# Routing stage: tokens centred by the transposing matmuls, factors applied later, three pairs deep

### Which function is being tuned?

```python
# t: (32 batches, 1024 tokens, 128 channels), after the recurrent layer and attention
t = t + _L1_ffn_ref(_ln_t(t), gate_w, gate_b, weight1, weight2)

def _ln_t(v, eps=1e-5):
    m = mean(v, axis=-1)
    s = var(v, axis=-1)
    return (v - m) / sqrt(s + eps)

def _L1_ffn_ref(x, gate_w, gate_b, weight1, weight2):
    logits = einsum('bsd,ed->bse', x, gate_w) + gate_b
    probs = softmax(logits, axis=1)                  # over the 1024 tokens
    vals, idx = top_k(probs.transpose(0, 2, 1), 8)
    ...
    pooled = einsum('bked,bke->bed', gathered, topv)
    ...                                              # two matmuls per expert with gelu between
```

### What does the change do?

The transposing matmuls of x take `centre` = ident - mean in the place of the identity, so that what is evicted into `raw` is the token less its mean. ScalarE squares it, VectorE sums the squares, and GpSimd makes the factor as before. The logits come from x as it lies in SBUF, by blocks of 128 tokens, with the gate weights multiplied by `centre` once at the start; the result has tokens on partitions. VectorE multiplies it by the tokens' factors, TensorE turns it to experts on partitions, ScalarE adds the bias. The pooling matmuls read `raw`, and the transposed weights are multiplied by the factors while they are evicted. The copies of x into `xs` go. There are six `raw` buffers, and a pair passes through three iterations of the loop.

In the diff "..." stands for lines left out, most of them removed ones that are printed above; SyncE now loads only the constants.

```diff
     GONE = -3.0e38
     with ExitStack() as ctx:
         st = Store(nc, ctx)
         ident = st.sb("ident_r", [128, 128])
+        mean_w = st.sb("mean_r", [C, C])
+        centre = st.sb("centre", [C, C])
         gate_w = st.sb("gate_w", [C, E])
+        gate_c = st.sb("gate_c", [C, E])
         gate_b = st.sb("gate_b", [2 * E, 1])
-        xs = [st.sb(f"xs{p}", [C, L]) for p in range(2)]
         half_neg = st.sb("half_neg_r", [Q, NQ])
-        bn = st.sb("bn_r", [Q, NQ, 6])
-        mv = st.sb("mv_r", [Q, NQ, 2])
         ve = st.sb("ve", [Q, NQ])
...
+        ss = st.sb("ss", [Q, NQ])
+        rs = [st.sb(f"rs{p}", [Q, NQ, 2]) for p in range(3)]
+        raw = [st.sb(f"raw{p}", [Q, NQ, C]) for p in range(6)]
+        sq = st.sb("sq", [Q, NQ, C])
+        lt = st.sb("lt", [Q, NQ, 2 * E])
         lg = st.sb("lg", [2 * E, L])
         ex = st.sb("ex", [2 * E, L])
         wt = st.sb("wt", [2 * E, L])
@@ -1221,29 +1217,32 @@
         top = st.sb("top", [2 * E, TOPK])
         sml = st.sb("sml", [2 * E, 4])
         ps_t = [st.ps(f"ps_rt{i}", [128, 512]) for i in range(2)]
+        ps_l = [st.ps(f"ps_rl{i}", [128, 512]) for i in range(2)]
         ps_u = [st.ps(f"ps_ru{i}", [128, 512]) for i in range(2)]
-        ps_l = [st.ps(f"ps_rl{i}", [128, 512]) for i in range(2)]
         ps_v = st.ps("ps_rv", [128, 512])
         ps_w = st.ps("ps_rw", [128, 512])
...
+        def by_batch(ap):
+            return ap.rearrange("t (k q e) -> t k q e", q=2, e=E)
         with nc.Block() as block:
             @block.sync
             def _(sp):
-                for dst, name in ((ident, "c_ident"), (gate_w, "L1_ffn_gate_w"), (gate_b, "L1_ffn_gate_b")):
+                for dst, name in ((ident, "c_ident"), (mean_w, "c_mean"), (gate_w, "L1_ffn_gate_w"),
+                                  (gate_b, "L1_ffn_gate_b")):
                     sp.dma_start(dst[:], d[name]).then_inc(loaded, 16)
...
+            def pe_t1(pe, b):
                 for h in range(2):
-                    pe.wait_ge(ln_ready, 2 * b + 1 + h)
-                    if after(b):
-                        pe.wait_ge(lnt_ready, 2 * b - 1 + h)
+                    if b:
+                        pe.wait_ge(raw_ready, 2 * b - 1 + h)
                     for i in range(4):
...
+                        j = 4 * h + i
+                        last = nc.tensor.matmul(ps_t[h][:, i * C:(i + 1) * C], x_sb[:, b, j * Q:(j + 1) * Q],
+                                                centre[:], start=(i == 0), stop=True, skip_group_check=True)
+                    last.then_inc(t1_done, 1)
+            def pe_logits(pe, j):
+                if j:
+                    pe.wait_ge(lt_ready, 2 * j)
                 for h in range(2):
...
+                    for i in range(4):
+                        k = 4 * h + i
+                        for q in range(2):
+                            at = i * 2 * E + q * E
+                            last = nc.tensor.matmul(ps_l[h][:, at:at + E], x_sb[:, 2 * j + q, k * Q:(k + 1) * Q],
+                                                    gate_c[:], start=(i == 0 and q == 0), stop=True,
+                                                    skip_group_check=True)
+                    last.then_inc(lgt_done, 1)
+            def pe_turn(pe, j):
+                for h in range(2):
+                    pe.wait_ge(lt_ready, 2 * j + 1 + h)
+                    if j:
+                        pe.wait_ge(lg_ready, 2 * j - 1 + h)
+                    for i in range(4):
+                        last = nc.tensor.transpose(ps_u[h][:, i * Q:(i + 1) * Q], lt[:, 4 * h + i, :], ident[:])
+                    last.then_inc(tr_done, 1)
+            def pe_t3(pe, j, h):
                 if h == 0:
                     pe.wait_ge(wn_ready, j + 1)
-                if h or after(j):
+                if h or j:
                     pe.wait_ge(wnt_ready, 2 * j + h)
                 for i in range(4):
                     k = 4 * h + i
-                    last = nc.tensor.transpose(ps_v[:, i * Q:(i + 1) * Q], wn[jp][:, k * Q:(k + 1) * Q], ident[:])
+                    last = nc.tensor.transpose(ps_v[:, i * Q:(i + 1) * Q], wn[j % 2][:, k * Q:(k + 1) * Q], ident[:])
                 last.then_inc(t3_done, 1)
-            def pe_pool(pe, j, jp):
+            def pe_pool(pe, j):
                 pe.wait_ge(wnt_ready, 2 * j + 2)
-                if after(j):
+                if j:
                     pe.wait_ge(pooled_read, j)
                 for q in range(2):
                     for k in range(NQ):
-                        last = nc.tensor.matmul(ps_w[:, q * 128:(q + 1) * 128], ln[2 * jp + q][:, k, :],
-                                                wn_t[:, k, :], start=(k == 0 and q == 0), stop=(k == NQ - 1),
-                                                skip_group_check=True)
+                        last = nc.tensor.matmul(ps_w[:, q * E:(q + 1) * E], raw[(2 * j + q) % 6][:, k, :],
+                                                wn_t[:, k, q * E:(q + 1) * E], start=(k == 0 and q == 0),
+                                                stop=(k == NQ - 1), skip_group_check=True)
                 last.then_inc(pool_done, 1)
...
             @block.tensor
             def _(pe):
...
+                pe.wait_ge(loaded, 64)
+                pe.wait_ge(centre_ready, 1)
+                nc.tensor.matmul(ps_w[:, 0:E], centre[:], gate_w[:]).then_inc(gate_done, 1)
+                pe.wait_ge(gate_ready, 1)
+                for it in range(NP + 2):
+                    if it < NP:
+                        pe_t1(pe, 2 * it)
+                        pe_t1(pe, 2 * it + 1)
+                    if it >= 2:
+                        pe_t3(pe, it - 2, 0)
+                    if 1 <= it <= NP:
+                        pe_turn(pe, it - 1)
+                    if it >= 2:
+                        pe_t3(pe, it - 2, 1)
+                    if it < NP:
+                        pe_logits(pe, it)
+                    if it >= 2:
+                        pe_pool(pe, it - 2)
+            def dve_var(dve, b):
+                dve.wait_ge(sq_ready, b + 1)
+                if b:
+                    dve.wait_ge(ve_ready, b)
+                nc.vector.tensor_reduce(ss[:], sq[:], AX_X, ALU.add).then_inc(ss_ready, 1)
+                dve.wait_ge(ss_ready, b + 1)
+                if b:
+                    dve.wait_ge(rs_ready, b)
+                nc.vector.tensor_scalar(ve[:], ss[:], 1.0 / C, 1e-5, ALU.mult, ALU.add).then_inc(ve_ready, 1)
+            def dve_scale(dve, j):
+                dve.wait_ge(rs_ready, 2 * j + 2)
                 for h in range(2):
...
+                    dve.wait_ge(lgt_done, 2 * j + 1 + h)
+                    if j:
+                        dve.wait_ge(tr_done, 2 * j - 1 + h)
+                    nc.vector.tensor_tensor(lt[:, 4 * h:4 * h + 4, :].rearrange("t k (q e) -> t k q e", q=2),
+                                            by_batch(ps_l[h][:]), factor(j, h), ALU.mult).then_inc(lt_ready, 1)
             def dve_top(dve, j):
-                dve.wait_ge(lg_ready, j + 1)
+                dve.wait_ge(lg_ready, 2 * j + 2)
                 apart(dve, waits_apart)
                 nc.vector.max(top[:], lg[:]).then_inc(top_ready, 1)
                 dve.wait_ge(top_ready, j + 1)
-                if after(j):
+                if j:
                     dve.wait_ge(wn_ready, j)
                 apart(dve, waits_apart)
                 nc.vector.match_replace(wt[:], top[:], lg[:], GONE).then_inc(gone_ready, 1)
@@ -1388,116 +1379,97 @@
             def dve_weights(dve, j):
                 dve.wait_ge(ex_ready, j + 1)
                 dve.wait_ge(gone_ready, j + 1)
-                nc.vector.reciprocal(sml[:, 2:3], sml[:, 1:2]).then_inc(wt_ready, 1)
+                nc.vector.reciprocal(sml[:, 2:3], sml[:, 1:2]).then_inc(sum_ready, 1)
                 nc.vector.scalar_tensor_tensor(wt[:], wt[:], GONE, ex[:], ALU.is_equal, ALU.mult
                                                ).then_inc(wt_ready, 1)
+            def dve_wnt(dve, j, h):
+                dve.wait_ge(t3_done, 2 * j + 1 + h)
+                if h == 0 and j:
+                    dve.wait_ge(pool_done, j)
+                nc.vector.tensor_tensor(wn_t[:, 4 * h:4 * h + 4, :].rearrange("t k (q e) -> t k q e", q=2),
+                                        by_batch(ps_v[:]), factor(j, h), ALU.mult).then_inc(wnt_ready, 1)
             @block.vector
             def _(dve):
...
+                dve.wait_ge(loaded, 64)
+                nc.vector.tensor_tensor(centre[:], ident[:], mean_w[:], ALU.subtract).then_inc(centre_ready, 1)
+                dve.wait_ge(gate_done, 1)
+                nc.vector.tensor_copy(gate_c[:], ps_w[:, 0:E]).then_inc(gate_ready, 1)
+                for it in range(NP + 2):
+                    if 1 <= it <= NP:
+                        dve_scale(dve, it - 1)
+                    if it < NP:
+                        dve_var(dve, 2 * it)
+                    if it >= 2:
```

(184 more changed lines are left out.)

6 lines of the change are left out of this document (removed).

### What does the profiler show before the change?

The page is one execution under the profiler, slowest core; times in us unless marked ns, Lnnn a source line. Parts: engine busy times, 40 slices in busy tenths (PEclk is TensorE's granted clock), DMA queues, the critical chain, the costliest instruction groups (busy, mean ns, idle before and its releaser), DMA issues. The chain is left out here.

```text
span 3231.0 us, 152593 instructions
## 1 busy us (share of the span) xinstructions
PE 2869.7 (89%) x64189; PEld 2511.4 (78%) x64189; DVE 1894.5 (59%) x10481; ACT 2000.5 (62%) x6522; POOL 721.4 (22%) x1225
## 2 busy tenths in 40 slices
PE   0799999999999999999999999588888887777785
PEld 0699999999999999999999999377677775555331
DVE  6455555555555555555555555577878786666115
ACT  3577777777777777777777777255555454554100
POOL 0122322323223232232222322111111111121000
PEclk9999999999999999999999999799999998888657
DMA  6000000000000000000000000100000002221578
GB/s 234 3 5 5 5 5 5 5 5 5 5 5 5 5 5 5 5 5 5 5 5 5 5 5 5 41 27 27 30 31 27 27 14 80 82 82 66 208 241 316
DMA packets 68574, 132.76 MB, mean 41 GB/s; under 512 B 24976, under 2 KB 30544, under 8 KB 67760
## 3 DMA queue, kind: packets, MB, share of 16 engines
q1 hardware_dynamic: 55264, 103.52, 8.9%
q10 hardware_dynamic: 10320, 11.09, 1.1%
q0 software_dynamic: 2304, 8.39, 0.6%
HBM read 79.44 MB, written 26.35 MB: 33 GB/s over the span
## 5 line engine op out<-in xcount | busy, mean ns | idle before, releaser
L574 DVE CUSTOM_DVE_ANT_1 h_parts<-ps_ta,h_parts 128x64 f16<-128x64 f32 x1024 | 230.2, 225 | 660.9 <-ACT ps_ta L494 659.8
L414 PE MATMUL ps_ha<-h_parts,w_hi 128*128 128x32 f16 x8192 | 519.5, 177 | 0.1
L492 ACT ACTIVATE h_parts<-ps_ha,z_undo 128x64 f16<-128x64 f32 x1024 | 319.4, 312 | 316.8 <-PE ps_ha L414 280.7
L414 PE MATMUL ps_ha<-h_parts,w_lo 128*128 128x32 f16 x8192 | 514.7, 176 | 0.0
L414 PE MATMUL ps_hb<-h_parts,w_lo 128*128 128x32 f16 x8192 | 514.7, 176 | 0.0
L414 PE MATMUL ps_hb<-h_parts,w_hi 128*128 128x32 f16 x8192 | 514.5, 176 | 0.0
L414 PEld LDWEIGHTS ps_ha<-h_parts,w_hi 128*128 128x128 f16 x8192 | 395.0, 96 | 62.4 <-issue 52.3
L414 PE MATMUL ps_ha<-h_parts,w_hi_s 128*128 128x32 f16 x8192 | 369.5, 176 | 0.5 <-DVE none L574 0.5
L414 PE MATMUL ps_hb<-h_parts,w_hi_s 128*128 128x32 f16 x8192 | 359.6, 176 | 0.0
L414 PEld LDWEIGHTS ps_hb<-h_parts,w_hi 128*128 128x128 f16 x8192 | 349.7, 96 | 0.0
L414 PEld LDWEIGHTS ps_ha<-h_parts,w_lo 128*128 128x128 f16 x8192 | 349.6, 96 | 0.0
(11 more groups left out here) (273 smaller groups left out, 8147.5 us busy)
## 6 DMA issues: line engine op xcount, KB each, us to landing
w<-in_w SPq DMA_DIRECT2D x32, 1024.0 KB
x_sb<-in_x SPq DMA_DIRECT2D x8, 2048.0 KB, 22.9
r_b<-s_ln SPq DMA_DIRECT2D x32, 512.0 KB, 3.6
xs<-x_sb SPq DMA_DIRECT2D x32, 512.0 KB, 2.9
out_y<-x_sb SPq DMA_DIRECT2D x32, 512.0 KB, 6.1
s_wn<-wn POOLq DMA_DIRECT2D x16, 512.0 KB, 3.5
wn_c<-s_wn ACTq DMA_DIRECT2D x16, 512.0 KB, 4.7
sm<-rows SPq DMA_DIRECT2D x384, 1.0 KB, 2.0
```

The source lines that it names most:

```text
L414: ins = nc.tensor.matmul(ps_h[half][i][:, p, m % 2, s // 2, :], w[:, k, m * 128:(m + 1) * 128], hx[q][:, k, r, :], start=False, stop=last, ...
L492: nc.scalar.activation(h_hi[p][:, 2 * half:2 * half + 2, s, :], z, ACT.Tanh, scale=z_undo[:, 0:1]).then_inc(hi_ready[half], 1)
L574: nc.vector.tensor_tensor_reduce(h_lo[p][:, 2 * half:2 * half + 2, s, :], h[half][:], h_hi[p][:, 2 * half:2 * half + 2, s, :], H_SCALE, -3 ...
```

### What were the times without the change?

| | |
|---|---|
| median of 3 runs | 3227.07 us (3220.56 to 3231.41) |
| the profiled execution | 3233.07 us, span 3231.0 us |
| mean granted TensorE clock | 0.941 |
| PE busy | 2869.7 us, 89% |
| weight loads (PEld) busy | 2511.4 us, 78% |
| ACT busy | 2000.5 us, 62% |
| DVE busy | 1894.5 us, 59% |
| POOL busy | 721.4 us, 22% |
| last eviction into `pooled` in `route` starts | 3013.73 us |

### Did it help?

Change in run time: -3.0%.

The changed kernel takes 3130.42 us, the median of 4 runs (3129.22 to 3134.49), against 3228.72 us for the kernel before on the same chip: a ratio of 0.9702, 95% interval 0.9682 to 0.9722, 98.3 us less.

What follows compares the result with a forecast made beforehand. The prediction took a ring through three engines to bound the routing stage; 16 x (18.9 - 14.3) = 74 us saved, less 2 us for constants, gave 3227 - 72 = 3155 us, range 3125 to 3190.

Steps and rivals of the forecast that it cites:

- a ring through three engines: Routing stage before the change: claimed to bound the kernel, not one engine, at 18.9 us a pair.
- ScalarE's order: Routing stage after the change: ScalarE's sequence of instructions and waits, claimed to bind at 13.4 us a pair.
- exponentials: ScalarE's exp in each pair after the change, put at 1.7 us.
- 0.9 us for semaphores and clock: Allowance added to the 13.4 us pair in the routing stage, giving 14.3 us.
- evict and square: ScalarE evicts and squares twice in each pair, with VectorE's sum between: 5.0 us.
- mask and scaling with their waits: Masking and scaling of the weights in each pair, waits included: 3.0 us.
- the forecast's sum: ScalarE's terms for one pair after the change, from evict and square to pooled: 13.4 us.
- TensorE's sum: TensorE's work per pair after the change (centring, logits, pooling, transposes): 11.8 us, so not filling the pair.
- The saving per pair: Routing stage: each of 16 pairs falls from 18.9 to 14.3 us, 74 us in all.
- the end of the stage: Drain of the routing stage, three pairs deep: claimed to stay about as long.
- The 2 us for the constants: Cost of making centre and gate_c, 2 us taken off the 74 us saving.
- The strongest way to the other side: Lower clock makes TensorE's 11.8 us 23.6; stage grows 75 us, to 3302 us; slower by over 0.3%: chance 0.04.

### Why was the prediction right in its time and wrong in its ring?

The time was forecast at 3155 us, range 3125 to 3190, and is 3130 us: in the range, 25 us below the middle. The saving was put at 72 us and is 98.3 us. Below, a pair is two of the 32 batches, and its time is taken from one MAX8 instruction to the next or, in the changed kernel's full pipe, from TensorE's starts.

**What bounded the kernel before: right.** The forecast said that a ring through three engines (each waiting for what the last one made) bound the pair, and no engine alone. With two more token buffers and one pair of issues swapped on TensorE and on ScalarE, and no work removed, the old kernel took 3179 us in the place of 3228. The buffers alone gave only 21 of these 49 us, although VectorE had waited 5.35 us in each pair for the pooling: the logits of the pair stood behind the same pooling matmuls in TensorE's queue, and MAX8 behind the logits, in a ring of 17.3 us where the pair took 18.7. One wait taken away showed the next.

**The main cause of the measured gain** is that the change cut this ring and moved work off VectorE, the engine that would have bound next; each is about half. With the old work, deeper buffers and another order are worth 49 us (3228 to 3179 us), shown by the runs. The rest, 1.43% by the ratios or 46 us, is what the new work gives on top of that. The size is a difference of two runs; its cause is read from their traces: with the ring cut, the old work ran into VectorE, busy for 98 of 120 us and waiting 1.8 us a pair for the power on GpSimd ahead of the normalisation; the new work has no normalisation of tokens, keeps VectorE busy for 79 of 120 us, and puts the load on TensorE, whose weight loads fill 112 of 120 us. The mean pair went from 19.14 to 15.61 to 13.03 us. The copies of x that the change also removed weren't tested alone; in the kernel before no wait between 2740 and 2920 us ended with a transfer. The two halves don't stand alone: the new work with four raw buffers, and with the pooling moved ahead of the centring so that it can run, took 3273 us, more than the kernel before.

**The step that failed: the ring that binds after the change.** It was named as ScalarE's order (evict, square, logits, exponentials, weights) and sized at 13.4 us plus 0.9 us for semaphores and clock. It isn't the one that binds, and it is shorter. With half the exponentials and weights left out the pair stayed at 13.41 us. With half of the pooling matmuls left out it fell to 11.94 us, and there ScalarE's order does bind, as TensorE waits for ScalarE and ScalarE never for TensorE: 13.4 was 1.5 us too long, and the 0.9 us on top had nothing behind it. The mis-sized terms are evict and square (5.0 against 4.5), mask and scaling with their waits (3.0 against 2.6), exponentials (1.7 against 1.5) and smaller ones. What binds is TensorE's queue with one detour over ScalarE and VectorE: 12.5 us of instructions and a wait of 0.92 us, 13.42 us in the full pipe. That this is the 13.4 us of the forecast's sum is chance: a ring that doesn't bind, sized too long, came out at the length of the one that does.

**TensorE's sum: too low.** It was put at 11.8 us, with 0.09 us for an instruction of 64 columns, and is 12.5 us. Both the logits and the pooling take 3.57 us for 32 instructions, 0.112 us each, where 2.9 us stood; centring (3.62 against 3.8 us) and transposes (1.7 against 2.2) were put a little too high. The centring's 32 instructions have 128 columns, and at the same clock take 3.62 us: half the columns save 0.05 us, as each instruction brings its own load of 128 weight columns and the loads stand back to back. The Trainium skill, "TensorE: Matmul & The Clock Gate", section "LDWEIGHTS (loading the stationary operand)", has the load go by its number of columns, 128/1.2 = 107 ns; the trace agrees at the full clock, with 112 ns from load to load. At the lower level, a granted clock of 0.50, the 32 loads of the last pooling took 6.90 us, 216 ns each, and there the measurement holds. The Trainium skill's "Perfetto Trace Analysis", section "Identifying the Most-Contended Engine", says that the matmuls' busy share is no good measure of TensorE, and to take the busy share of its weight loads (beside the floating-point work done); here the matmuls rise from 78% to 95% of the stretch, the loads from 58% to 94%, and the run with half the pooling shows that TensorE's instructions now set the pair.

**The saving per pair and the start of the stage: both too small.** 18.9 - 14.3 = 4.6 us was forecast for each of 16 pairs; 19.14 - 13.03 = 6.1 us came in 15 intervals, 91.7 us. In the full pipe a pair takes 13.42 us, and about 6 of the 91.7 us come from shorter intervals at the ends, above all the last, 8.1 us long, in whose iteration nothing is left to centre. The forecast kept the end of the stage as it was, which held (14.8 and 15.8 us), but said nothing of the start: the first MAX8 comes 14.0 us after the first eviction where it came after 22.7, and the trace has the first logits on TensorE at 2691.5 us, ahead of the first sum of squares, since they no longer need normalised tokens. That is 8.7 us. The 2 us for the constants can't be told apart: the first eviction is at 2688.6 us where it was at 2689.2, but with other edits to either kernel it came as early as 2683.8 us, so 2 us don't show.

**The strongest way to the other side did not come.** The extra instructions were to hold TensorE at its lower clock. In the middle of the stage the granted clock, a mean over its two levels of 1.2 and 2.4 GHz, rose from 0.86 to 1.00. Before, TensorE stood idle for 4 to 5 us in each pair, and the four transposes behind the gap took 1.06 us where they take 0.60 us at the full clock; after the change its longest waits are under 1 us. The clock rose with more instructions and shorter waits. In the kernel with four raw buffers the same instructions stood behind waits of 5 us and were granted 0.73. How many of the 98 us are due to that alone was not isolated.

### What carries over to other kernels?

When a wait is to be removed, follow the next ring through the same instruction before giving it its full price: a buffer that frees a 5.35 us wait was worth 1.6 us a pair, because another queue had its next consumer behind the same matmuls. For a pipeline over several engines write down, for each engine, the issue order and what each issue waits for; work of an older pair belongs behind the work that others wait for, and the depth of the buffers must allow that order. Where each float32 instruction brings its own 128 weight columns and streams 64 or 128, price TensorE by its weight loads and not by the columns streamed.

### What did the runs show that was not expected?

- A float32 instruction of 64 moving columns costs 0.112 us and one of 128 columns 0.113 us, if each has its own weights of 128 columns.
- Depth and order together can be worth more than the work: the same instructions with four buffers, and in an order that four buffers allow, took 143 us longer than with six (3273 against 3130 us), 22.4 us a pair against 13.0, with the granted clock at 0.73.
- Two rings 1.5 us apart (13.41 and 11.94 us) show up in the pairs of cuts: cutting work from the second alone leaves the pair as it is, cutting 1.79 us from the first alone gains 1.48 us, and cutting both gains the 1.79 us.
